# Slot attention in one block: context rows as the values, fp32r products for the updates

## The diff under test

All of the slot part becomes one block without loops of the hardware. The values are no longer made: the update products take the normalised context rows themselves, whose last column is overwritten with ones, so that the update's last row carries the count that VectorE summed before. `wv` and `wu` are multiplied into one matrix ahead of the iterations. ScalarE makes an fp32r high part of the exponentials by a copy, VectorE the low part by a subtraction, GpSimd the two parts of the weighted rows; three fp32r products for each bank replace one fp32 product. Keys are read in place. The adds run three tiles behind the scores (two before). Loading, normalising, turning, keys and the slots' first queries are interleaved, and the work between the loops is done in halves of four tiles. Other parts get semaphores of the slot part again (`sig(name, True)`), with nothing else changed. Cut to its core; the functions of the kernel before that it removes are those shown above from `load_constants` to `slot_attention`, without `layernorm_rows`, `norms_and_clears`, `transpose_rows`, `project_rows` and `keep`:

```diff
+    projected = k.ps[:, 0:4, :].rearrange("p b (t c) -> p (b t) c", c=256)
...
+            for n in range(3):
+                load(n)
...
+            def score(it, i):
+                g, n = it * N + i, rows_of_tile(i)
+                r = i % RING
+                at = slice(i * P, i * P + n)
+                if i >= RING:
+                    wait(pe, "expd", g - RING + 1)
+                if it == 0 and i % PREP == 0:
+                    wait(pe, "low", i // PREP + 1)
+                if it == 0 and i == 2:
+                    wait(pe, "combined_kept", 1)
+                for c in range(2):
+                    if i == 0:
+                        wait(pe, "q_low", 2 * it + c + 1)
+                    pe.matmul(scores[r][0:n, c, :], k_high[:, at], q_high[:, columns[c]], start=True, stop=False)
+                    pe.matmul(scores[r][0:n, c, :], k_low[:, at], q_high[:, columns[c]], start=False, stop=False)
+                    last = pe.matmul(scores[r][0:n, c, :], k_high[:, at], q_low[:, columns[c]], start=False, stop=True)
+                done("scored", last)
+
+            def add(it, i):
+                g, n, r = it * N + i, rows_of_tile(i), i % RING
+                wait(pe, "valued", g + 1)
+                wait(pe, "copied", g + 1)
+                wait(pe, "subbed", g + 1)
+                for c in range(2):
+                    bank = k.ps[:, 4 + c, :]
+                    pe.matmul(bank, value_high[0:n, r, :], probs_high[0:n, r, columns[c]], start=i == 0, stop=False)
+                    pe.matmul(bank, value_low[0:n, r, :], probs_high[0:n, r, columns[c]], start=False, stop=False)
+                    last = pe.matmul(bank, value_high[0:n, r, :], probs_low[0:n, r, columns[c]], start=False, stop=i == CT)
+                done("added", last)
...
+            wait(pe, "constants", 4)
+            for n in range(PIECES):
+                turn(n)
+                if n == 0:
+                    key_bias()
+                if n == 7:
+                    value_bias()
+                    transpose_values()
+                if n == 8:
+                    combine()
+                if n == 1:
+                    wait(pe, "scaled", 1)
+                if n >= 1:
+                    project(n - 1)
+            project(PIECES - 1)
+            wait(pe, "combined_kept", 1)
+            for h in range(2):
+                turn_rows(h, "q_normed", "q_turned", h + 1)
+            for h in range(2):
+                wait(pe, "low", PIECES)
+                query(0, h)
+            for it in range(ITERATIONS):
+                for i in range(N):
+                    score(it, i)
+                    if i >= LAG:
+                        add(it, i - LAG)
+                for i in range(N - LAG, N):
+                    add(it, i)
+                if it == 0:
+                    wait(pe, "counted", N)
+                    done("summed", pe.matmul(k.ps[:, 3, 511:512], sums[:], k.ones[:, 0:1], start=True, stop=True))
+                for h in range(2):
+                    wait(pe, "updated", 2 * it + h + 1)
+                    for t in halves[h]:
+                        last = pe.matmul(projected[:, t, 0:D + 1], update[:, t * P:(t + 1) * P], combined[:], start=True,
+                                         stop=True)
+                    done("rows_made", last)
+                for h in range(2):
+                    turn_rows(h, "m_normed", "m_turned", 2 * it + h + 1)
...
+            def exponential(it, i):
+                g, n, r = it * N + i, rows_of_tile(i), i % RING
+                wait(act, "bias", g + 1)
+                wait(act, "subbed", g - RING + 1)
+                done("expd", act.activation(probs[0:n, r, :], flat(scores[r][0:n]), ACT.Exp, bias=small[0:n, r, 1:2],
+                                            scale=SLOT_SCALE, accum_out=small[0:n, r, 2:3]))
+                wait(act, "expd", g + 1)
+                wait(act, "added", g - RING + 1)
+                done("copied", act.activation(probs_high[0:n, r, :], probs[0:n, r, :], ACT.Copy))
...
+            keep_turned(PIECES - 1)
+            keep_high(PIECES - 2)
+            keep_high(PIECES - 1)
+            wait(act, "columns", 16)
+            keep_queries(0)
+            for it in range(ITERATIONS):
+                for i in range(N):
+                    exponential(it, i)
+                act.activation(scratch[:, 0:1], k.ones[:, 0:1], ACT.Gelu)
+                wait(act, "vsum", 1)
+                wait(act, "added", (it + 1) * N)
+                for h in range(2):
+                    done("updated", act.activation(update[:, columns[h]], k.ps[:, 4 + h, :], ACT.Identity, bias=vsum[:]))
+                for h in range(2):
+                    wait(act, "m_turned", 2 * it + h + 1)
+                    done("m_kept", act.activation(turned[:, columns[h]], k.ps[:, 6 + h, :], ACT.Identity,
+                                                  bias=k.col("L0_xcond_lnm_b"), scale=k.col("L0_xcond_lnm_g")))
+                for h in range(2):
+                    wait(act, "w1_made", 2 * it + h + 1)
+                    done("gelu", act.activation(hidden[:, columns[h]], k.ps[:, 4 + h, :], ACT.Gelu, bias=k.col("L0_xcond_b1")))
...
+            def slot_normal(source, to, tiles):
+                for t in tiles:
+                    last = v.tensor_scalar(to[:, t, :], source[:, t, :], moments[:, t, 0:1], root[:, t:t + 1], ALU.subtract,
+                                           ALU.mult)
+                return last
...
+            def invert(it, i):
+                g, n, r = it * N + i, rows_of_tile(i), i % RING
+                wait(v, "expd", g + 1)
+                wait(v, "weighed", g - RING + 1)
+                done("inverted", v.reciprocal(small[0:n, r, 3:4], small[0:n, r, 2:3]))
+
+            def bound(it, i):
+                g, n, r = it * N + i, rows_of_tile(i), i % RING
+                wait(v, "scored", g + 1)
+                done("largest", v.reduce_max(small[0:n, r, 0:1], flat(scores[r][0:n]), axis=AX))
+                wait(v, "largest", g + 1)
+                done("bias", v.tensor_scalar(small[0:n, r, 1:2], small[0:n, r, 0:1], -SLOT_SCALE, None, ALU.mult))
+
+            def subtract(it, i):
+                g, n, r = it * N + i, rows_of_tile(i), i % RING
+                wait(v, "copied", g + 1)
+                wait(v, "added", g - RING + 1)
+                done("subbed", v.tensor_tensor(probs_low[0:n, r, 0:TOKENS], probs[0:n, r, 0:TOKENS],
+                                               probs_high[0:n, r, 0:TOKENS].bitcast(F32), ALU.subtract))
...
+            wait(v, "constants", 4)
+            for n in range(PIECES):
+                stats(n)
+                if n == 1:
+                    scale_weights()
+                if n >= 1:
+                    shift(n - 1)
+                if n == 2:
+                    wait(v, "biases", 1)
+                    key_bias()
+                if n == 5:
+                    wait(v, "x", 16)
+                    slot_stats(k.x, range(TT), "x_varied")
+                if n == 6:
+                    wait(v, "x_rooted", 1)
+                    done("x_normed", slot_normal(k.x, normed, range(TT)))
+                if n == 8:
+                    arrange()
+                if n == 9:
+                    keep_combined()
+                    wait(v, "made", 1)
+                    slot_stats(slots, range(TT), "q_varied")
+                if n == 10:
+                    wait(v, "q_rooted", 1)
+                    for h in range(2):
+                        done("q_normed", slot_normal(slots, normed, halves[h]))
+                if n >= 4:
+                    key_low(n - 4)
+            shift(PIECES - 1)
+            for n in range(PIECES - 4, PIECES):
+                key_low(n)
+            query_low(0)
+            for it in range(ITERATIONS):
+                for i in range(N):
+                    bound(it, i)
+                    if i:
+                        invert(it, i - 1)
+                        subtract(it, i - 1)
+                invert(it, N - 1)
+                subtract(it, N - 1)
+                if it == 0:
+                    wait(v, "summed", 1)
+                    done("vsum", v.tensor_scalar(vsum[:], k.ps[:, 3, 511:512], EPS_ATTN, None, ALU.mult))
+                wait(v, "biased", it + 1)
+                for h in range(2):
+                    wait(v, "rows_made", 2 * it + h + 1)
+                    keep(k, v, v.reciprocal(inverse[:, 4 * h:4 * h + 4].unsqueeze(2), projected[:, 4 * h:4 * h + 4, D:D + 1]))
+                    for t in halves[h]:
+                        last = v.scalar_tensor_tensor(slots[:, t, :], projected[:, t, 0:D], inverse[:, t:t + 1],
+                                                      slots[:, t, :], ALU.mult, ALU.add)
+                    keep(k, v, last)
+                    slot_stats(slots, halves[h], "m_varied")
+                for h in range(2):
+                    wait(v, "m_rooted", 2 * it + h + 1)
```

(215 more changed lines are left out.)

482 lines of the change are left out of this document (213 added, 269 removed).

## What the kernel has to compute

```python
x_in = _ln(x, lnkv_g, lnkv_b)                # x: the 6404 context rows
k = x_in @ wk + bk
v = x_in @ wv + bv
slots = q_mu + jnp.exp(q_logsig) * noise     # noise: the normalised tokens
for _ in range(3):
    prev = slots
    q = _ln(slots, lnq_g, lnq_b) @ wq + bq
    logits = jnp.einsum('bnd,bkd->bnk', k, q) / scale
    attn = jax.nn.softmax(logits, axis=-1) + EPS_ATTN
    attn = attn / jnp.sum(attn, axis=1, keepdims=True)
    upd = jnp.einsum('bnk,bnd->bkd', attn, v)
    slots = upd @ wu + bu + prev
    h = _ln(slots, lnm_g, lnm_b) @ w1 + b1
    slots = jax.nn.gelu(h, approximate=False) @ w2 + b2 + slots
    slots = _ln(slots + x_cls[:, None, :], lnp_g, lnp_b)
```

## The kernel as it stood

| what | before |
|---|---|
| median of three runs | 3694.49 us (3694.09 to 3701.91) |
| profiled execution | 3696.8 us, span 3695.0 us |
| granted TensorE clock, mean | 0.925 |
| TensorE, VectorE, ScalarE, GpSimd busy | 88%, 69%, 41%, 45% |
| first and last row maximum of the slot loops start | 120.7 and 715.1 us |
| ScalarE: last normalised context row; last key piece | 32.27 and 73.77 us |
| granted clock 185 to 277 us (in a loop), 277 to 370 us (with the work between two loops) | 1.00 and 0.69 |

### Its profile

One profiled execution on the slowest core, in us unless ns is written; L12 is line 12 of the kernel. 1 busy time (PEld: TensorE's weight loads), 2 busy tenths in 40 slices (PEclk: granted clock), 3 DMA queues, 4 the chain that ended last, 5 costly groups with the idle time before them and its releaser, 6 DMA issues. The chain is left out here.

```text
span 3695.0 us, 52448 instructions
## 1 busy us (share of the span) xinstructions
PE 3261.3 (88%) x18307; PEld 1830.0 (50%) x18307; DVE 2541.0 (69%) x4276; ACT 1522.6 (41%) x1875; POOL 1656.7 (45%) x1085
## 2 busy tenths in 40 slices
PE   3795969848734899999999999999999999999977
PEld 2463635523332455555555555555555555555435
DVE  6786868765324877687687777777777768768531
ACT  4231323324411344444444544444444444444432
POOL 1222212211122265565565566566556556556750
PEclk9896979956667999999999999999999999999988
DMA  1000000000031000000000000000000000000000
GB/s 59 0 0 1 0 0 0 0 12 1 1 106 49 3 1 1 1 4 1 1 4 1 1 4 1 1 1 4 1 1 4 1 1 2 1 1 1 1 25 6
DMA packets 20393, 27.92 MB, mean 8 GB/s; under 512 B 5064, under 2 KB 12368, under 8 KB 20048
## 3 DMA queue, kind: packets, MB, share of 16 engines
q1 hardware_dynamic: 18832, 21.83, 1.8%
q0 software_dynamic: 1344, 3.15, 0.3%
HBM read 21.30 MB, written 3.67 MB: 7 GB/s over the span
## 5 line engine op out<-in xcount | busy, mean ns | idle before, releaser
L2017 ACT ACTIVATE pair_probs<-banks 128x1024 f32<-128x1024 f32 (+1 forms) x944 | 965.5, 1026 | 1035.9 <-PE banks L1927 984.0
L2066 DVE TENSOR_REDUCE pair_peaks<-banks 128x1 f32<-128x512 f32 (+1 forms) x1800 | 1086.0, 666 | 271.7 <-PE banks L1909 258.2
L2159 POOL TENSOR_TENSOR pair_total_pool<-pair_total_pool,pair_probs 128x1536 f32<-128x1536 f32 x208 | 724.6, 3484 | 754.0 <-DVE pair_total L2080 748.8
L1950 PE MATMUL banks<-pair_probs,pair_values 128*64 128x512 f32 (+1 forms) x3776 | 873.1, 600 | 0.0
L1909 PE MATMUL banks<-pair_k_high,pair_q_high 64*128 64x512 f32 (+1 forms) x1920 | 567.0, 441 | 27.4 <-DVE pair_peaks L2059 14.9
L2148 POOL TENSOR_TENSOR pair_total_pool<-pair_total_pool,pair_probs 128x1024 f32<-128x1024 f32 x224 | 536.0, 2393 | 39.1 <-POOL pair_total_pool L2159 20.6
L2080 DVE TENSOR_TENSOR pair_total<-pair_total,pair_probs 128x512 f32<-128x512 f32 (+2 forms) x464 | 457.9, 987 | 94.6 <-ACT pair_probs L2017 69.4
L1950 PEld LDWEIGHTS banks<-pair_probs,pair_values 128*64 128x64 f32 (+1 forms) x3776 | 248.3, 136 | 473.0 <-issue 385.1
L1927 PE MATMUL banks<-pair_q_shift,pair_one_rows 64*128 64x512 f32 (+1 forms) x1888 | 475.7, 396 | 3.1 <-ACT pair_probs L2017 3.1
L1909 PEld LDWEIGHTS banks<-pair_k_high,pair_q_high 64*128 64x128 f32 x1920 | 262.6, 184 | 356.3 <-issue 211.7
L1927 PE MATMUL banks<-pair_q_high,pair_k_high 64*128 64x512 f32 (+1 forms) x1888 | 427.0, 391 | 0.0
(11 more groups left out here) (312 smaller groups left out, 3484.8 us busy)
## 6 DMA issues: line engine op xcount, KB each, us to landing
expert_w<-in_fc SPq DMA_DIRECT2D x32, 256.0 KB, 3.7
context_rows<-in_ctx SPq DMA_DIRECT2D x10, 320.0 KB, 5.7
dense_w<-in_We SPq DMA_DIRECT2D x2, 1024.0 KB
experts_in<-expert_zeros SPq DMA_DIRECT2D x1, 1024.0 KB, 3.9
expert_b<-in_fc_b SPq DMA_DIRECT2D x2, 512.0 KB, 4.9
expert_rows<-experts_in SPq DMA_DIRECT2D x16, 64.0 KB, 2.0
experts_out<-expert_result POOLq DMA_DIRECT2D x4, 256.0 KB, 4.3
row_parameters<-in_rows SPq DMA_DIRECT2D x1, 896.0 KB, 7.8
```

The costliest lines, as they stand in the source:

```text
L1950: last = pe.matmul(out[heads[head], :], values[0:n, ring_of(h // 2, i // 4), i % 4, heads[head]], probs_of(h, i)[0:n, head, :], start=i == ...
L2017: act.activation(probs_of(h, i)[0:n], slot(e)[0:n], ACT.Exp, scale=1.0 / 8.0).then_inc(S["expd"].sem, 1)
L2066: v.reduce_max(peaks[:, head, t, b:b + 1], fill_bank(f, head)[:, 0:width(b)], axis=AX).then_inc(S["peaked"].sem, 1)
L2159: pool.tensor_tensor(pooled[:], pooled[:], three, ALU.add).then_inc(S["pooled"].sem, 1)
```

## A guess before measuring

TensorE was taken to bound the loops, with VectorE joining it as limit after the change. Savings of 34 + 59 + 55 = 148 us take 3694 to about 3550 us; predicted 3553 us, between 3515 and 3610 us.

## Measured

The kernel now needs 3.9% less time.

The kernel after takes 3552.9 us (3550.18 to 3554.49), against 3696.55 us for the kernel before in the same job: ratio 0.9609, 95% interval 0.9592 to 0.9625, or 143.6 us less.

The account below looks back on a forecast made before the run.

Parts of the forecast that it names:

- the start: Up to the first exponential, at 122.11 us before: value products and sum go, preparation overlaps, reaching about 67 us, 55 us saved.
- the loops: Loops over context tiles: 2.9 us a tile instead of 3.12 us, 153 × 0.22 = 34 us saved.
- the gaps between loops: From one loop's last maximum to the next loop's first: 68 us falls to 46 us, 22 us saved twice.
- the stretch behind the last loop: After the last loop over context tiles: one block, halves and shorter normalisation save about 15 us.
- TensorE at 2.8 us a tile: In the loops: six fp32r products replace four fp32 passes, so twelve products at 0.23 us take 2.8 us.
- VectorE needs about 2.85 us: In the loops: subtraction 1.23 us, maximum 1.23 us and two small operations make VectorE the limit together with TensorE.
- the 2.9 us a tile: In the loops: the pace taken for each context tile with TensorE and VectorE both limiting, 0.22 us less than before.
- A gap of 46 us: Between loops: one block, halves and normalisation as one operation bring the 68 us to 46 us.
- ScalarE's work of 3.7 us a piece over ten pieces: In the start: this work, plus start and queries, sets the first exponential at about 67 us.
- The strongest way to a slower kernel: In the loops: exponential, copy and subtraction chain with the maximum, about 4.3 us a tile, near 3760 us; slower had chance 0.04.

## Afterwards

### Why the prediction was right, and where its terms were off

**The total.** 3553 us were forecast and 3552.9 us measured, but agreement to 0.1 us is luck. The four terms, for the start, the loops, the gaps between loops and the stretch behind the last loop, were 55, 34, 44 and 15 us where 50.3, 42.8, 39.8 and 6.9 us came: three were too large and one too small. Their sum, 148 us from 3694 us, gives 3546 us, and the forecast was put 7 us above it, with no term for the difference. What follows the slot part is the same program and differed by 7 us between the two profiles.

**The main cause.** The slot part became 139.8 us shorter. 42.8 us of that lie in the loops over context tiles and come from three fp32r products in place of one fp32 product. The other 97 us lie outside the loops, and they are work as well as waiting: there VectorE's busy time fell from 171.9 to 118.9 us and its idle time from 127.4 to 83.4 us. The values and their sum are no longer made, and stages that used to follow one another overlap in halves. Two runs show the two sides. With the one fp32 product put back for the three fp32r products the kernel took 3591.2 us, and the loops 41.1 us more. With every wait outside the loops made to wait for both halves of the slots, in the same single block with the same operations, it took 3609.7 us: the gaps between loops went from 47.4 and 46.5 back to 68.2 and 62.5 us (68.1 and 65.6 in the kernel before).

**Loops: mechanism right, size too small.** The forecast had TensorE at 2.8 us a tile with twelve products at 0.23 us, and it runs at 2.77. The step that missed is the claim that VectorE needs about 2.85 us and becomes the limit too, and from it the 2.9 us a tile. The sum of durations overstates a chain on one engine: 1.22, 0.15, 0.16 and 1.23 us add to 2.76 us, but the next maximum starts 2.57 us after the last, since each operation starts up to 0.09 us before the one ahead is recorded as ended. With one product fewer TensorE would need 2.31 us, and tiles came every 2.57 us. The steady saving of 0.35 us times 150 tiles would be 53 us; 10 are missing: 7 because the first tiles of each loop before also ran below 3.12 us (2.75 to 3.0), the rest because GpSimd's addition of the row bias bu holds up each new loop once. Without that addition the three loops took 8.1 us less.

**Gaps: size right, reason incomplete.** A gap of 46 us was estimated, and 47.4 and 46.5 were measured; the saving came out 4 us below the forecast, mostly because the second gap of the kernel before was 65.6 us and not 68. The estimate named the barriers of the blocks, the halves and the shorter normalisation together. The run with joined waits shows that the halves are worth 20.8 and 16.0 us a gap (the 20.8 at a lower granted clock, 0.59 against 0.71, the 16.0 at nearly the same, 0.70 against 0.71), so the one block with its other operations, without the halves, gains 0 and 3 us there. In its first gap VectorE works less than in the kernel before, 27.1 instead of 35.0 us, but is idle more, 41.1 instead of 33.1 us. It keeps the half-size operations, and no run made the one block with full-size ones, so what the block alone would bring is not shown. "Perfetto Trace Analysis" of the Trainium skill says, in its section "Optimizing Scalar/DVE Operations", that where these engines are not saturated but cause bubbles on others, breaking up instructions may let work be completed sooner. The trace agrees: VectorE and TensorE are busy for only 28.0 and 24.6 us of the 47.4, and VectorE waits 6.24 us for the product with w2 in halves and 12.42 us with joined waits. That run has the same broken-up operations, so here it is the separate waits that pay.

**Behind the last loop: too large.** 15 us were forecast and 6.9 came. In that stretch the kernel before did not have the queries that a gap has, so there was less to hide, 44.9 instead of 68 us, and the forecast did not look at it.

**Start: right in what goes and overlaps, wrong in what sets the pace.** The first maximum moved from 120.7 to 70.4 us. 11.0 us of that are the sum of the values: the kernel before without it had its first maximum at 109.7 us. 9.2 us are the interleaving of the slots' preparation with the keys: with that preparation moved behind the last key part the first maximum came at 79.6 us. The other 30 us are read from the traces only. In that run the last key part is ready at 54.9 us, 19.8 us before the last values of the kernel before (74.7 us), and the rest of the chain is 10.3 us shorter. No run separated the value products from the overlap of normalising and turning. The step that missed is the forecast's pace: ScalarE's work of 3.7 us a piece over ten pieces. The first pieces came 3.2 us apart, but the last ones 8 to 9 us apart, where ScalarE waited 5.29 and 5.68 us for VectorE's row shift. VectorE in its turn had stood idle there for 5.27 and 4.57 us, waiting in order for the products that combine the weights. With the slots' preparation moved away the last pieces still came 6.5 and 7.6 us apart, so it was not the only brake. No run took those products away.

**The other side.** The strongest way to a slower kernel that the forecast named, exponential, copy and subtraction locked into one chain at about 4.3 us a tile and 3760 us in all, did not happen. VectorE waits for the copy only at the start and end of a loop (5.5 us in six waits over all three loops), since it takes the next tile's maximum first.

### What to carry to other kernels

Between two loops, look at how long the busiest engine waits for the others' round trip, and try to split that round trip in halves: here the separate waits for each half were worth 20.8 and 16.0 us, where the whole change had shortened the gaps by 20.7 and 19.1 us. Three products at the fast rate beat one fp32 product with its two passes of 0.43 us when the engines that make the parts have room, and the room is to be measured from start to start, not by adding durations. A helper engine's large operation can be dearer than its time, if it holds up the parts that the next products wait for: GpSimd's addition of 3.4 us cost the first loop 5.7 us.

### What the runs showed of the hardware

**VectorE and GpSimd hold each other up.** GpSimd's 128x128 product of row and scale took 0.40 us in the kernel before, where it ran beside VectorE's maximum over PSUM. Now it starts with VectorE's subtraction between two SBUF tiles and its median is 1.34 us. In the second loop (all engines; the row of the cast ends the wait):

```profile
329.98 1.23 DVE L651 TENSOR_TENSOR slot_probs_low<-slot_probs,slot_probs_high 128x1024 fp32r<-128x1024 f32 x1
...
330.12 1.34 POOL L766 TENSOR_TENSOR value_tile<-context_rows,slot_small 128x128 f32<-128x128 f32 x1 [0.53 <-DVE slot_small L638]
...
331.53 0.29 POOL L769 CAST value_high<-value_tile 128x128 fp32r<-128x128 f32 x1
```

It ends at 331.46 us, 0.25 us behind the subtraction. In the first loop, at a moment when VectorE was idle, the same product of the same kernel took 0.40 us again, so it is not the product itself that changed. It goes the other way too: beside GpSimd's full-size addition of bu (2.40 us from 276.41 us) the subtraction took 3.25 us instead of 1.23, and it ended 1.1 us behind the addition. The first row is GpSimd's, the second VectorE's:

```profile
95.98 0.40 POOL L766 TENSOR_TENSOR value_tile<-context_rows,slot_small 128x128 f32<-128x128 f32 x1
...
276.65 3.25 DVE L651 TENSOR_TENSOR slot_probs_low<-slot_probs,slot_probs_high 128x1024 fp32r<-128x1024 f32 x1
```

The Trainium skill, "SBUF — State Buffer", section "SBUF: two separate sides", describes the port pair that the two share as "an exclusive lock, not a bandwidth split": of a VectorE operation with two SBUF inputs and a GpSimd operation that reads SBUF, the one that starts first has the pair for its whole length, and the other is blocked. The trace agrees, with 0.40 against 1.34 us where the subtraction started first, and 1.23 against 3.25 us where GpSimd did.

**That wait can reach TensorE, and then its clock.** In the first loop GpSimd also sums the rows, four operations a tile. With the addition of bu behind the fifth tile it fell behind (GpSimd, then TensorE, of the kernel after):

```profile
87.36 3.38 POOL L809 TENSOR_TENSOR slots<-slots,row_parameters 128x1024 f32<-128x1024 f32 x1
90.70 1.37 POOL L766 TENSOR_TENSOR value_tile<-context_rows,slot_small 128x128 f32<-128x128 f32 x1
```

```profile
90.03 0.39 PE L439 MATMUL banks<-q_low,k_high 128*128 128x512 f32 x1
93.02 0.80 PE L449 MATMUL banks<-slot_probs_high,value_high 128*128 128x512 f32 x1 [2.60 <-POOL value_low L771]
93.61 0.63 PE L450 MATMUL banks<-slot_probs_high,value_low 128*128 128x512 f32 x1
94.03 0.63 PE L451 MATMUL banks<-slot_probs_low,value_high 128*128 128x512 f32 x1
```

TensorE was idle for 2.60 us, and from 93 to 99 us its granted clock was 0.50, which is 1.2 GHz: products came 0.43 instead of 0.23 us apart. One step of the loop took 6.80 us. Without the addition all steps there took 2.66 us, TensorE did not run dry there, the granted clock was 1.00 over the whole loop, and the loop took 136.6 instead of 142.3 us.

The clock does not fall every time. In the run with joined waits TensorE was idle almost as long at the same place, yet the granted clock stayed at 1.00:

```profile
97.57 0.50 PE L457 MATMUL banks<-slot_probs_high,value_high 128*128 128x512 f32 x1 [2.48 <-POOL value_low L779]
```

There the step took 4.38 us and the loop 139.6 us. So of the 5.7 us that the addition cost the first loop, about half was waiting and about half the lower clock; this split is an estimate from the two runs.
